# Reordering the start, the hand-over to the weighting loop and the tail of a graph attention kernel

## The diff under test

- Start: ten products of a zeroed tile run on TensorE before any input is there; the load of the attention weights moves to ScalarE's queue and the second chunk of xT ahead of the small loads; ScalarE runs one tiny copy first; the small products that need these loads stand further back among the `gat_product`s.
- Adjacency tiles: `block_sums` and `block_masks` alternate by pairs of tiles (before: only the first pair did).
- Flag: its five tiny VectorE operations come before the level table. ScalarE and TensorE enter the branch earlier, with part of the row sums and of the edge cell's first chunk inside it.
- Hand-over: row sums of tile 13 after the logarithms, VectorE's part of edge chunk 2 in the loop, ScalarE's reading of edge chunk 3 in the loop, and TensorE's wait for that reading only in the last chunk of the loop.
- Loop: in the first chunk every fourth block gives one of VectorE's two clamped heads to ScalarE. Node residual at block 14; its statistics, moments and variance at block 15 of the same chunk (before: all at 14); `norm_factors` at block 1 of the chunk after (before: at block 0).
- Tail: the last column chunk of `conv` is two halves in two banks, the last variance needs fewer operations, the shift takes over the halving of the mean.

```diff
@@ -29,6 +29,7 @@
 LEVELS = 10
+WARM_UP = 10
@@ -108,12 +109,14 @@
 CONV_BANKS = [3, 4, 5, 6]
-OUT_BANKS = [0, 1, 2, 7, 3]
+OUT_BANKS = [1, 2, 7, 3, 4]
+HALF = BANK // 2
 ...
 GROUPS = [(0, 8), (8, 12), (12, 16)]
+SHIFT_BEHIND = [2, 4]
@@ -182,7 +185,7 @@
-    if b < NB:
+    if b < NB and b % 4 != 3:
             x_blocks = t["x"].rearrange("(b p) f -> p b f", p=P)
-            sp.dma_start(gatW[:, :, :], t["gat_W"].rearrange("h k f -> k h f")).then_inc(S["gat_in"], 16)
-            sp.dma_start(xT[:, 0:BANK], t["xT"][:, 0:BANK]).then_inc(xT_in[0], 16)
+            def load_features(c):
+                sp.dma_start(xT[:, c * BANK:(c + 1) * BANK], t["xT"][:, c * BANK:(c + 1) * BANK]).then_inc(xT_in[c], 16)
+
+            load_features(0)
+            load_features(1)
 ...
                 sp.dma_start(dst, src).then_inc(S["prep_in"], 16)
-            for c in range(1, NC):
-                sp.dma_start(xT[:, c * BANK:(c + 1) * BANK], t["xT"][:, c * BANK:(c + 1) * BANK]).then_inc(xT_in[c], 16)
+            load_features(2)
+            load_features(3)
@@ -713,25 +719,29 @@
+            act.dma_start(gatW[:, :, :], t["gat_W"].rearrange("h k f -> k h f")).then_inc(S["gat_in"], 16)
 ...
                 act.dma_start(dst, src).then_inc(S["consts_in"], 16)
+            act.wait_ge(S["zeroed"], 1)
+            nc.scalar.activation(wa[:, 0:1], wa[:, 0:1], ACT.Copy)
             act.wait_ge(S["zeroed"], 3)
+
 ...
-            for j in range(TPC):
+            for j in range(2 * TPC):
 ...
                                  ps[:, 4, 0:6].rearrange("p (h s) -> p s h", s=2), ACT.Copy).then_inc(S["wa_ready"], 1)
-            for j in range(TPC, 2 * TPC):
+            for j in range(2 * TPC, 3 * TPC):
 ...
             nc.scalar.activation(u_rows, ps[:, 5, :], ACT.Copy).then_inc(S["u_out"], 1)
-            for j in range(2 * TPC, NB):
+            for j in range(3 * TPC, NB):
@@ -763,14 +773,15 @@
-            early_sums(0, 2)
+            early_sums(0, 3)
 ...
-            early_sums(2, 4)
-            act.wait_ge(S["ns_mm"], 1)
-            nc.scalar.activation(nsT[:, 0:BANK], ps[:, 0, :], ACT.Copy).then_inc(S["ns_early"], 1)
+            def first_rows_out():
+
+                act.wait_ge(S["ns_mm"], 1)
+                nc.scalar.activation(nsT[:, 0:BANK], ps[:, 0, :], ACT.Copy).then_inc(S["ns_early"], 1)
@@ -791,12 +802,6 @@
                 nc.scalar.activation(g_h[:, i % 2, :], g_r[:, i % 2, :], ACT.Tanh).then_inc(S["edge_cand"], 1)
-
-            early_sums(4, 5)
-            act.wait_ge(S["gate_ready"], 1)
-            edge_out(0)
-            edge_candidate(0)
-            early_sums(5, 8)
@@ -874,28 +879,41 @@
+                first_rows_out()
+                act.wait_ge(S["gate_ready"], 1)
+                edge_out(0, "RHI")
+                early_sums(3, 4)
+                edge_candidate(0)
+                edge_out(0, "Z")
+                early_sums(4, 8)
                 sums_tile(12)
-                sums_tile(13)
 ...
                 log_exp(1)
-                edge_out(1, "IZ")
+                edge_out(1, "I")
                 lse_rows()
+                edge_out(1, "Z")
                 edge_candidate(1)
-                edge_out(2)
+                sums_tile(13)
+                edge_out(2, "RHI")
+                other_depths(0)
+                block_exp(0)
+                edge_out(2, "Z")
+                other_depths(1)
+                block_exp(1)
                 edge_candidate(2)
-                other_depths(0)
-                other_depths(1)
-                block_exp(0)
-                edge_out(3)
 ...
                     c, j = block_of(b)
-                    if b + 1 < NB * NC:
+                    if 0 < b < NB * NC - 1:
 ...
                         other_depths(b + LOOKAHEAD)
+                    if b == 1:
+                        edge_out(3, "RH")
                     if b == 3:
+                        edge_out(3, "IZ")
+                    if b == 6:
@@ -922,10 +940,9 @@
                 for n, (first, last) in enumerate(PIECES):
-                    c = first // TPC
-                    act.wait_ge(S["conv_out"], c + 1)
-                    nc.scalar.activation(outT[:, first * P:last * P],
-                                         ps[:, CONV_BANKS[c], first * P - c * BANK:last * P - c * BANK],
+                    act.wait_ge(S["conv_out"], n + 1)
+                    bank = CONV_BANKS[n] if n < NC else 0
+                    nc.scalar.activation(outT[:, first * P:last * P], ps[:, bank, 0:(last - first) * P],
@@ -1125,6 +1145,7 @@
+            V.memset(neg[:, 0, 0:BANK + P], 0.0).then_inc(S["warm_ready"], 1)
@@ -1216,11 +1233,15 @@
-            def edge_mixed(i):
-
-                k, base, cols = i % 2, EDGE_OPS * i, slice(EDGE_CHUNKS[i] * BANK, (EDGE_CHUNKS[i] + 1) * BANK)
+            def edge_change(i):
+
+                k, cols = i % 2, slice(EDGE_CHUNKS[i] * BANK, (EDGE_CHUNKS[i] + 1) * BANK)
 ...
                 V.tensor_tensor(g_i[:, k, :], xT[:, cols], g_h[:, k, :], ALU.subtract).then_inc(S["edge_vec"], 1)
+
+            def edge_mixed(i):
+
+                k, base, cols = i % 2, EDGE_OPS * i, slice(EDGE_CHUNKS[i] * BANK, (EDGE_CHUNKS[i] + 1) * BANK)
@@ -1228,9 +1249,6 @@
                                        op0=ALU.mult, op1=ALU.add).then_inc(S["edge_vec"], 1)
-
-            edge_gated(0)
-            edge_mixed(0)
@@ -1324,7 +1352,7 @@
                 dve.wait_ge(S["pow2_done"], n + 1)
-                V.scalar_tensor_tensor(out=shift[:, tiles], in0=mean2[:, tiles], scalar=-1.0, in1=rstd2[:, tiles],
+                V.scalar_tensor_tensor(out=shift[:, tiles], in0=mean2[:, tiles], scalar=-0.5, in1=rstd2[:, tiles],
@@ -1341,9 +1369,15 @@
                                 ALU.subtract).then_inc(S["fin_moment"], 1)
+                V.scalar_tensor_tensor(out=var2[:, tiles], in0=stats2[:, tiles, 2], scalar=P * EPS, in1=stats2[:, tiles, 5],
+                                       op0=ALU.add, op1=ALU.add).then_inc(S["fin_moment"], 1)
                 dve.wait_ge(S["fin_moment"], 3 * n + 2)
-                variance(mean2[:, tiles], spread2[:, tiles], var2[:, tiles], stats2[:, tiles, 2], stats2[:, tiles, 5],
-                         "fin_moment", 3 * n + 2, "fin_step", 3 * n, "fin_var")
+                V.scalar_tensor_tensor(out=spread2[:, tiles], in0=spread2[:, tiles], scalar=0.25, in1=spread2[:, tiles],
+                                       op0=ALU.mult, op1=ALU.mult).then_inc(S["fin_step"], 1)
+                dve.wait_ge(S["fin_moment"], 3 * n + 3)
+                dve.wait_ge(S["fin_step"], n + 1)
+                V.scalar_tensor_tensor(out=var2[:, tiles], in0=var2[:, tiles], scalar=1.0 / P, in1=spread2[:, tiles],
+                                       op0=ALU.mult, op1=ALU.add).then_inc(S["fin_var"], 1)
@@ -1458,9 +1492,15 @@
                     dve.wait_ge(S["cell_mm"], cell_index(c, "Ttotal") + 1)
-                    residual(c, rows_of(c), cell_bank(c, "Ttotal"), cell_read_sem(c, "Ttotal"),
-                             cell_index(c, "Ttotal") // 2 + 1, False)
-
+                    residual_sums(c, rows_of(c), cell_bank(c, "Ttotal"), cell_read_sem(c, "Ttotal"), False)
+
+                def node_stats(c):
+
+                    residual_stats(c, rows_of(c), cell_read_sem(c, "Ttotal"), cell_index(c, "Ttotal") // 2 + 1)
+
+                edge_gated(0)
+                edge_change(0)
+                edge_mixed(0)
@@ -1468,9 +1508,8 @@
                 edge_gated(1)
+                edge_change(1)
                 edge_mixed(1)
-                edge_gated(2)
-                edge_mixed(2)
@@ -1478,11 +1517,19 @@
                         depths(b + LOOKAHEAD)
-                    if j == 0 and c > 1:
+                    if j == 1 and c > 1:
                         norm_factors(c - 2, scale_chunk[:, :])
+                    if b == 0:
+                        edge_gated(2)
+                    if b == 1:
+                        edge_change(2)
                     if b == 2:
+                        edge_mixed(2)
+                    if b == 5:
                         edge_gated(3)
-                    if b == 4:
+                    if b == 7:
+                        edge_change(3)
+                    if b == 8:
@@ -1500,6 +1547,9 @@
                         node_rows(c - 1)
+                    if j == 15:
+                        node_stats(c - 1)
+                        residual_variance(c - 1)
@@ -1512,6 +1562,8 @@
                 node_rows(c)
+                node_stats(c)
+                residual_variance(c)
@@ -1524,16 +1576,17 @@
                     for g, (start, end) in enumerate(GROUPS[:-1]):
-                        if end == first:
+                        if SHIFT_BEHIND[g] == n:
 ...
                 shift_piece(len(GROUPS) - 1, *GROUPS[-1])
+                dve.wait_ge(S["fin_shift"], len(GROUPS))
                 for i in range(NB - VECTOR_TILES, NB):
```

(102 more changed lines are left out.)

## The computation

```python
def _gru_cell(x, hstate, Wih, Whh, bih, bhh):
    gi = x @ Wih.T + bih
    gh = hstate @ Whh.T + bhh
    ...
    r = sigmoid(ir + hr); z = sigmoid(iz + hz); n = tanh(inn + r * hn)
    return (1.0 - z) * n + z * hstate
def _gat_head(h, node_adj, edge_adj, W, a):
    hW = h @ W
    hp = (node_adj > 0) @ hW
    hm = (node_adj < 0) @ hW
    e_plus = leaky_relu(concatenate([hp, hm], axis=1) @ a, ALPHA)[:, 0]
    ...
    att = softmax(where(edge_adj > 0, e_plus[None, :], ...), axis=1)
    return att * edge_adj @ hW
...
# layer 0: dn = de = diagonal of adj, h = x, adj without its diagonal
edge_output = _gru_cell(adj0 @ h, h, edge weights)
edge_support = sum over 3 heads of _gat_head(h, adj0, adj0, ...) / 3
node_output = _gru_cell(edge_support, h, node weights)
x = layernorm(x + de * edge_output + dn * node_output)
# layer 1: A = adj + I, r = rowsum(A) ** -0.5
x = layernorm(x + (r * A * r) @ (x @ W.T + b))
```

## The kernel as it stood

| what | value |
|---|---|
| time, median of 3 runs | 402.17 us (400.58 to 403.16) |
| profiled execution: its own time, span | 402.82 us, 401.0 us |
| busy: TensorE, ScalarE, VectorE | 373.1, 276.0, 251.3 us |
| 130 to 145 us: TensorE busy, granted clock | 10.78 of 15 us, 0.77 |
| 80 to 100 us: DMA | 409 GB/s (325 in 40 to 60, 341 in 60 to 80) |
| `depths`, one head (L1357) | 490 ns |
| `weigh` (L1371) | 1759 ns |
| `block_exp` (L832) | 1483 ns |
| `other_depths`, one head (L825) | 711 ns |
| an edge-cell operation of VectorE (L1213 to L1229), 5 for each chunk | 0.69 us |

### One profiled run, no edit

How to read it: one execution, slowest core, us unless ns; L and a number is a source line. 1 busy time by engine, 2 the same in 40 slices (tenths; PEclk the granted TensorE clock), 3 DMA queues, 4 the chain that set the end, 5 groups by cost and what they waited for, 6 DMA issues and landing times.

```text
span 401.0 us, 3615 instructions
## 1 busy us (share of the span) xinstructions
PE 373.1 (93%) x1196; PEld 164.7 (41%) x1196; DVE 251.3 (63%) x477; ACT 276.0 (69%) x333; POOL 25.5 (6%) x31
## 2 busy tenths in 40 slices
PE   3999999999799599999999899998999999999990
PEld 1543333343344244444444344443444444444440
DVE  0055443215317899997889979999694855374064
ACT  2377597428857888999999999999996660401015
POOL 1000000100000000300000500003100003001012
PEclk9999999999999799999999999999999999999996
DMA  8999999999964102334425383230203339553003
GB/s 239 379 420 364 320 324 306 379 415 404 364 260 172 41 3 101 106 105 183 186 89 200 155 314 105 102 123 20 97 0 105 106 111 412 185 235 106 0 0 105
DMA packets 25197, 76.61 MB, mean 191 GB/s; under 512 B 2977, under 2 KB 9298, under 8 KB 19026
## 3 DMA queue, kind: packets, MB, share of 16 engines
q1 hardware_dynamic: 24018, 75.87, 51.8%
q10 hardware_dynamic: 1152, 0.43, 0.4%
HBM read 75.22 MB, written 1.07 MB: 190 GB/s over the span
## 4 chain that ended last, share of the span: by engine, by line
PE 43%; ACT 24%; DVE 14%; issue 9%; DMA 7%; SPq 2%; ACTq 0%; POOLq 0%; POOL 0%; DVEq 0%
PE ps L1980 13%; PE ps L1939 11%; ACT arena L832 10%; ACT arena L825 8%; PE ps L1793 8%; DMA ring<-in_adj 6%; DVE arena L1371 5%; PE ps L1815 4%; DVE arena L1357 3%; ACT arena L738 3%; PE ps L1954 1%; PE ps L1956 1%; DMA xT<-in_xT 1%; PE ps L1800 1%; SPq L434 1%
## 5 line engine op out<-in xcount | busy, mean ns | idle before, releaser
L1939 PE MATMUL ps<-arena 128*128 128x512 f32 x384 | 172.8, 602 | 7.0 <-ACT g_z L781 4.2
L1371 DVE TENSOR_TENSOR arena<-arena,ring 128x1536 f32<-128x1536 f32 x64 | 112.5, 1759 | 8.2 <-ACT arena L832 8.2
L1939 PEld LDWEIGHTS ps<-arena 128*128 128x128 f32 x384 | 73.2, 193 | 100.6 <-issue 90.1
L832 ACT ACTIVATE arena<-arena 128x1536 f32<-128x1536 f32 x64 | 94.9, 1483 | 10.9 <-DVE arena L1357 7.5
L825 ACT ACTIVATE arena<-arena,neg_depth 128x512 f32<-128x512 f32 x112 | 74.9, 711 | 9.2 <-PE ps L1939 9.1
L1980 PE MATMUL ps<-ring,supT 128*128 128x512 f32 x128 | 57.9, 592 | 0.0
L1357 DVE TENSOR_SCALAR arena<-arena,neg_depth 128x512 f32<-128x512 f32 x80 | 37.8, 490 | 12.6 <-PE ps L1939 12.4
L1793 PE MATMUL ps<-ring,x_nat 128*128 128x512 f32 x96 | 45.1, 607 | 0.0
L742 ACT ACTIVATE arena<-ring 128x2048 fp8e4<-128x2048 f32 x16 | 30.2, 1906 | 10.8 <-DVE ring L1138 10.7
L1980 PEld LDWEIGHTS ps<-ring,supT 128*128 128x128 f32 x128 | 23.9, 190 | 27.7 <-issue 27.7
L1141 DVE TENSOR_SCALAR arena<-ring 128x2048 bf16<-128x2048 f32 x16 | 19.6, 1227 | 18.1 <-PE ps L1804 17.9
(11 more groups left out here) (158 smaller groups left out, 282.1 us busy)
## 6 DMA issues: line engine op xcount, KB each, us to landing
ring<-in_adjT SPq DMA_DIRECT2D x48, 1024.0 KB, 6.8
ring<-in_adj SPq DMA_DIRECT2D x16, 1024.0 KB, 8.7
arena<-lse_rows SPq DMA_DIRECT2D x4, 768.0 KB, 6.1
xT<-in_xT SPq DMA_DIRECT2D x4, 256.0 KB, 5.9
arena<-in_diag_row SPq DMA_DIRECT2D x4, 256.0 KB, 6.3
x_nat<-in_x SPq DMA_DIRECT2D x1, 768.0 KB, 14.0
out<-arena SPq DMA_DIRECT2D x1, 512.0 KB, 3.3
x_nat<-in_x SPq DMA_DIRECT2D x1, 256.0 KB, 8.3
```

Of the source, the lines that this page charges most:

```text
L832: nc.scalar.activation(weights[:, b % ESLOT, :, :], weights[:, b % ESLOT, :, :], ACT.Exp, scale=-1.0).then_inc(S["exp_block"], 1)
L1371: V.tensor_tensor(weights[:, e, :, :], weights[:, e, :, :], adj_block.unsqueeze(1).broadcast_to([P, HEADS, BANK]), ALU.mult).then_inc(S["w ...
L1939: last = mm(ps[:, acc_bank(c), :], gat_x[:, j, h, :], weights[:, j % ESLOT, h, :], start=j == 0 and h == 0, stop=j == NB - 1 and h == HEAD ...
```

## Measured

Run time went down by 1.3%.

| kernel | median | lowest to highest | runs |
|---|---|---|---|
| before | 401.68 us | 400.58 to 403.16 | 4 |
| changed | 396.78 us | 395.48 to 397.63 | 4 |

The ratio is 0.9873, 95% interval [0.9826, 0.992]: 1.3% faster, 4.9 us, where 10.5 were forecast. To read this number one has to know that the kernel before spreads: over 79 executions it took from 394.99 to 403.91 us, 25 of them under 398.5 and 43 over 400, and the four of the table, like the one traced ahead of the prediction, all lie at the long end. The changed kernel took 394.44 to 398.53 in 16 executions.

A forecast was written before the change was run, and what follows sets the result against it. It took a chain of full engines (ScalarE, then TensorE) to hold the middle nearly unchanged, with gains in three stretches on the path: 4.5 + 3 + 3 - 1.5 + 1.5 = 10.5 us, so 391.7 us, range 386.5 to 397.5.

The forecast's parts named there:

- 5 us for the idle products, of which 4 count: Start: ten idle products bring the faster rate from the first piece, saving about 5 us; VectorE's splitting limits it to 4.
- Pairing the tiles saves 2.6 us.: Adjacency tiles: twelve pieces in a row take 5.31 us, two runs of six 5.68; seven pairs save 2.6 us.
- cut 6.6 us to 4.5: Start and tiles: the DMA must keep up and slots come free in pairs, so 4.5 of 6.6 us are kept.
- VectorE's splitting ends last.: Start: VectorE's splitting of the projections ends last, so 4 of about 5 us from the faster rate count.
- The exponential of the logarithms 3 us sooner, the first weighting 3 us more.: Hand-over: earlier branch and one moved sum bring the exponential 3 us; one edge chunk moved into the loop, about 3 more.
- In the first chunk 1.5 us come back.: Loop, first chunk: VectorE paces it; 3.45 us of added edge work minus four clamps of 0.49 loses 1.5 us.
- Tail and residual 1.5 us.: End of the kernel and node residual: the tail and the shorter residual save 1.5 us.

## Afterwards

### Why the prediction was half right

Forecast were 391.7 us, a gain of 10.5; measured were 396.78, a gain of 4.9.

**The main cause.** The ten idle products on TensorE ahead of the first input make the measured gain. Put alone into the kernel before, they gave 396.69 us in 12 runs, none above 397.53, beside 399.95 for the kernel before; the whole change gave 396.78 and 396.37; and the whole change without them gave 400.02 beside 400.60. The kernel before starts its attention products (x times the attention weights) on a TensorE that has done nothing: pieces take 0.67 to 0.73 us, later ones 0.38. In one trace the faster rate was there at 9.1 us and the kernel took 395.88 us; in two others it came only after 13 and after 18 us and the kernel took 401.03 and 402.82. In all six traces with idle products the first piece already runs at the faster rate. This step of the prediction (5 us for the idle products, of which 4 count) was right in mechanism, and in size for the execution that it was read from: the first adjacency product came 3.5 us earlier in the changed kernel, 5.2 with the idle products alone. What it missed is that this execution lies at the long end of a spread of 9 us. Beside 23 executions with a median of 397.63 us the whole change gained 1.3 us, and beside the 14 of them below 401 us nothing (ratio 0.9985, interval 0.9954 to 1.0017). That the time fell into the forecast range (386.5 to 397.5 us) and the gain came out over 1% is in part luck: the four executions of the kernel before in the first comparison were all above 400.5.

The Trainium skill, page "TensorE: Matmul & The Clock Gate", Part 1 on the clock gate, says that an idle TensorE starts at the lower of its two rates (1.2 against 2.4 GHz) and that the moment of the rise differs between executions of one kernel. By the lengths of the pieces the traces agree; the granted clock of the profile does not show the lower rate there (last section). The page puts the cost below 1% of a typical span; here the late rise goes with a first adjacency product 4.7 us later, of 401, and an execution 7 us longer, so the measurement decides.

**The rest of the change nets nothing, out of two parts that cancel.** It was forecast at 6 us or more. Hand-over, loop and tail alone, with the start as before, gave 397.97 us beside 400.60, a gain of 2.6; put on top of the changed start they gained 3.0 to 3.4 (399.81 to 396.78 and 396.37). The rest of the start (order of the loads and of the small products, tiny copy, pairs) loses as much: idle products and all of it, with the old hand-over, took 399.81 us (398.69 to 401.08, none of 10 runs below the slowest with the idle products alone), 3.1 us more than the idle products alone, though on another chip, where the kernel before took 0.65 more. The idle products with the new hand-over and the old start were not run; by these differences they would take about 393 to 395 us, an estimate.

Trace against trace (the changed kernel at 396.1 us of span against the one with idle products alone at 394.0) it starts the adjacency 1.4 us later, takes 3.1 us more for the tiles, 2.0 less from there to the first weighting and 0.4 less from there to the end.

- *"Pairing the tiles saves 2.6 us."* It failed. The pairs do run faster (12 pieces in 5.42 us and not twice 2.84), but two waits come with them: up to 1.3 us for a late tile, and 1.4 to 2.7 us, in all five traces with pairs, for the diagonal blocks of the last four tiles, which GpSimd clears when their loads have landed; with the idle products alone TensorE passes this point without waiting. In the changed kernel's first trace the stretch of the tiles took 52.06 us beside 52.67 to 53.11 before, in its second 55.78. Taking the pairs out again changed nothing measurable (396.48 us). The prediction had named the loads as the limit and cut 6.6 us to 4.5; that was too little.
- *"VectorE's splitting ends last."* It does, and costs more than thought: the small products that it needs stand behind twice as many attention products, and only four pieces (before: twelve) are left to run beside it, so TensorE waits 2.3 us for it, in all six traces with this order. In four of them the twelve pieces behind this wait took 7.08 us and not 5.39; in the three of these where they start at 22.2 to 22.4 us the granted clock from 22 to 26 us was 0.57 to 0.66, and 1.00 in the changed kernel's first trace, where they took 5.39. Taking out the pairs won nothing back, so this order is where the rest of the start most likely loses; it was not put back alone.
- *"The exponential of the logarithms 3 us sooner, the first weighting 3 us more."* Both mis-sized: together 2.3 us between the first traces of the two kernels, 2.0 from the idle products alone to the changed kernel, 3.0 with the start as before. The exponential came 1.6 us sooner (2.6 with the start as before). The level products, whose place the change left, end 34.2 to 35.0 us after the products behind the tiles in all traces of the kernel before, of the changed one and of the one with idle products alone, and the exponential waits for them, not only for ScalarE; moving ScalarE's wait away (candidate behind the row sums) gave 396.48 us against 396.37. Behind the exponential the way to the first weighting took 12.5 to 12.7 us and not 13.1: VectorE, with one edge chunk less ahead, now waits 0.78 and 2.33 us for the logarithms to come back from memory.
- *"In the first chunk 1.5 us come back."* About right: 2.07 us.
- *"Tail and residual 1.5 us."* Too low: 1.45 in the tail and 1.1 in the second and third chunk.

The sum was wrong by counting as separate savings what one chain (loads, tiles, level products, logarithms through memory) holds together, and by pricing the new order of the start at nothing. The two long traced executions of the kernel before lose 1.6 to 1.8 us more than the short one behind the level products; 1.2 to 1.4 us wait there for a tile's load, ahead of ScalarE's row sums, and the short one has no such wait. Why that load lands later there stays open.

### What to carry to other kernels

Before costing a rearrangement against one trace, look at how far the kernel's own executions spread and which kind the trace shows; a gain may be the removal of the bad kind. A few idle products on an otherwise waiting TensorE cost nothing here and made its first work run at the faster rate in every trace, while moving dependent work further back opened a new idle gap that undid part of it. When a change has several parts, run each alone: here one part's loss of 2 to 3 us hid another's gain of as much. And an earlier start is worth only what the loads behind it can follow: check the waits at the next hand-over, not the rate of the stage that was sped up.

### What the runs showed of the hardware that was not expected

- The granted clock of the profile (the column PEclk, 1.00 for 2.4 GHz) read 1.00 from 13.0 to 17.4 us in the kernel before, where pieces took 0.67 us against 0.38 later. The lengths of the pieces, not that column, showed the lower rate there. After the 2.28 us wait in the changed kernel's second trace, where twelve pieces took 7.08 us, the column did show it, 0.66 from 22 to 26 us:

```profile
core 0: us, PE busy (x) PEld busy (x) DVE busy (x) ACT busy (x) POOL busy (x), PEclk, DMA share, GB/s
22.00:26.00 4.00, 3.83 (x6) 1.69 (x7) 2.88 (x5) 3.95 (x3) 0.00 (x0) 0.66 1.02 424
```

- Where the engines enter the branch, each has a stretch in which it runs nothing and waits for nothing that the profile shows: ScalarE 4.0 to 5.5 us, VectorE 5.2 to 6.75 (in the changed order), TensorE 1.0 to 1.4 before and 1.9 to 2.4 in the changed order. The Trainium skill, page "Runtime: NRT & Kernel Launch", section "Instruction fetch mechanics", says that a taken branch can force a fetch of its target before execution goes on; the traces show the stall, not its cause. Entering earlier moved these stalls ahead and did not shorten them.
